# One product for both parts of the row table in a spectral analysis stage, with the row and split work dealt out anew

## The edit

In the row transform both parts of the table stand side by side in one operand of 128 columns, so that a part of x meets them in one product. PSUM then holds two sums of 64 columns for a channel (with the table's high part, and with its low part), and a chunk fills four banks in four units of 4 channels and one half of x. They are not added there: ScalarE rounds both sums into `half_dft`, VectorE subtracts the rounded first sum alone, and the column transform takes three operands (first sum rounded, second sum rounded, rest of the first) with a table of 128 columns whose two halves VectorE adds at the end. The product of two low parts is now computed as well. The shares are dealt out anew: ScalarE rounds 5 channels of 8 and POOL 3; VectorE subtracts 4 and POOL 4; moments are taken of 4 channels in every chunk and squares of the other 4. ScalarE rounds a chunk ahead. Three buffers that other stages own are borrowed for space.

```diff
--- before.py
+++ after.py
...
-    dft_parts = np.stack(split(dft), 1).reshape(2, 2, 2, P, 2 * M1).transpose(3, 0, 1, 2, 4)
+    by_rows = dft[0].reshape(H, 2, NKH, R).transpose(0, 3, 1, 2).reshape(H, 2 * M1)
+    row_table = np.concatenate(split(by_rows), 1).reshape(2, P, 2 * 2 * M1).transpose(1, 0, 2)
+    col_table = np.concatenate(split(dft), 2).reshape(2, 2, P, 2 * 2 * M1).transpose(2, 0, 1, 3)
...
-        squares = sb("squares", [P, B, NG], at=early)
-        records = sb("records", [P, B, NCH + NCH // 2, 2 * 2, 3], at=early)
-        analysis(nc, B, x, dft_parts, spec, squares, records, bank)
+        squares = w3[:].rearrange("p s a b m -> p (s a b m)").bitcast(F32)[:, 0:B * NG].rearrange("p (b g) -> p b g", b=B)
+        records = sb("records", [P, B, STAT * NCH, 2 * 2, 3], at=early)
+        analysis(nc, B, x, row_table, col_table, spec, squares, records, bank, w5, spec_parts)
...
-        half_dft = sb("half_dft", [P, 2, 2, R, C, 2, NKH], F16)
-        t_parts = sb("t_parts", [P, 2, 2, 2, 2 * M1], F16)
-        x_squared = [sb(f"x_squared{n}", [P, 2, GROUP * W], mybir.dt.bfloat16) for n in range(CHG - 1)]
+
+
+        half_dft = sb("half_dft", [P, 2, 2, R, C, 2 * NKH], F16)
+        half_low = [v.rearrange("p (q c n) -> p q c n", q=R, c=C) for v in (
+            w5[:].rearrange("p s a b m -> p (s a b m)")[:, 0:R * C * 2 * NKH],
+            spec_parts[:].rearrange("p c f -> p (c f)"))]
+        t_rows = sb("t_rows", [P, 2, 2 * 2 * M1], F16)
+        t_cols = sb("t_cols", [P, 2, 2, 2 * 2 * M1], F16)
+        x_squared = [sb(f"x_squared{n}", [P, 2, GROUP * W], mybir.dt.bfloat16) for n in range(CHG - STAT)]
...
-        POOL_CH = GROUP
+
+        UNITS = 2 * 2
+        PER_IMAGE = NCH * UNITS
+        HIGH_CH = CH - 3
+        LOW_CH = CH - 4
 
         def channels(v, first, end):
             return v[:, :, first:end, :].rearrange("p h c x -> p h (c x)")
 
-        def recorded(k):
-
-            return [(CHG - 1, k)] + ([(CHG - 2, NCH + k // 2)] if k % 2 else [])
-
-        def rows_out(k, part, xh):
-            return half_dft[:, part, xh, :, CH * k:CH * (k + 1), :, :].rearrange("p q c r g -> p c q (r g)")
-
-        def rows_in(k, xh):
-            return bank[2 * (k % 2) + xh][:, :].rearrange("p (c q n) -> p c q n", c=CH, q=R)
+        def unit_channels(k, u):
+            return slice(CH * k + CH // 2 * (u // 2), CH * k + CH // 2 * (u // 2 + 1))
...
         def _(pe):
-            pe.sem_inc(rows_done, NCH)
+            pe.sem_inc(rows_done, PER_IMAGE)
             pe.sem_inc(cols_done, 1)
-            pe.wait_ge(tables_loaded, 16)
+            pe.wait_ge(tables_loaded, 32)
+
+            def rows(b, k):
+                pe.wait_ge(low_ready, b * NCH + (k + 1))
+                pe.wait_ge(pool_low_ready, b * NCH + (NCH + k + 1))
+                for u in range(UNITS):
+                    half, xh = u // 2, u % 2
+                    pe.wait_ge(rows_low, b * PER_IMAGE + (k * UNITS + u + 1))
+                    for n in range(CH // 2):
+                        c = CH // 2 * half + n
+                        for yh in range(2):
+                            for xp in range(2):
+                                last = nc.tensor.matmul(
+                                    bank[u][:, 4 * M1 * n:4 * M1 * (n + 1)],
+                                    parts[k][:, xp, yh, c, P * xh:P * (xh + 1)], t_rows[:, yh, :],
+                                    start=(yh == 0 and xp == 0), stop=(yh == 1 and xp == 1))
+                    last.then_inc(rows_done, 1)
+
+            def columns(b):
+
+                pe.wait_ge(rows_low, b * PER_IMAGE + (UNITS + PER_IMAGE))
+                pe.wait_ge(cols_summed, b + 1)
+                for g in range(NKH):
+                    todo = [(xh, r, part) for xh in range(2) for r in range(2) for part in range(3)]
+                    for n, (xh, r, part) in enumerate(todo):
+                        rows_of = half_dft[:, xh, part] if part < 2 else half_low[xh]
+                        last = nc.tensor.matmul(bank[UNITS + g // 4][:, 4 * M1 * (g % 4):4 * M1 * (g % 4 + 1)],
+                                                rows_of[:, :, :, NKH * r + g].rearrange("p q c -> p (q c)"),
+                                                t_cols[:, r, xh, :], start=(n == 0), stop=(n == len(todo) - 1))
+                last.then_inc(cols_done, 1)
 
             def image(b, first):
                 for k in range(NCH):
-                    pe.wait_ge(low_ready, b * NCH + (k + 1))
-                    pe.wait_ge(pool_low_ready, b * NCH + (NCH + k + 1))
-
-                    pe.wait_ge(rows_low, b * NCH + (k + 1))
-                    for c in range(CH):
-                        for xh in range(2):
-                            out = bank[2 * (k % 2) + xh][:, 2 * M1 * c:2 * M1 * (c + 1)]
-                            todo = [(yh, xp, tp) for yh in range(2) for xp, tp in ((0, 0), (0, 1), (1, 0))]
-                            for n, (yh, xp, tp) in enumerate(todo):
-                                last = nc.tensor.matmul(out, parts[k][:, xp, yh, c, P * xh:P * (xh + 1)],
-                                                        t_parts[:, 0, tp, yh, :].rearrange(
-                                                            "p (r g q) -> p q r g", r=2, q=R), start=(n == 0),
-                                                        stop=(n == len(todo) - 1))
-                    last.then_inc(rows_done, 1)
+                    rows(b, k)
                     if k == 0 and not first:
                         columns(b - 1)
-
-            def columns(b):
-
-                pe.wait_ge(rows_low, b * NCH + (2 + NCH))
-                pe.wait_ge(cols_copied, b + 1)
-                for g in range(NKH):
-                    out = bank[4][:, 2 * M1 * g:2 * M1 * (g + 1)]
-                    todo = [(xh, r, hp, tp) for xh in range(2) for r in range(2) for hp, tp in ((0, 0), (0, 1), (1, 0))]
-                    for n, (xh, r, hp, tp) in enumerate(todo):
-                        last = nc.tensor.matmul(out, half_dft[:, hp, xh, :, :, r, g].rearrange("p q c -> p (q c)"),
-                                                t_parts[:, r, tp, xh, :], start=(n == 0), stop=(n == len(todo) - 1))
-                last.then_inc(cols_done, 1)
 
             image(0, True)
             with pe.Fori(1, B) as b:
@@ -303,96 +314,115 @@
                 for k in range(NCH):
                     pool.wait_ge(chunk_loaded[k], b * 32 + 32)
 
-                    pool.wait_ge(rows_done, b * NCH + (k + 1))
+                    pool.wait_ge(rows_done, b * PER_IMAGE + (k + 1) * UNITS)
                     pool.sem_inc(pool_waited, 1)
-                    nc.gpsimd.tensor_copy(channels(parts[k][:, 0], CH - POOL_CH, CH),
-                                          channels(tile[k], CH - POOL_CH, CH)).then_inc(pool_high_ready, 1)
+                    nc.gpsimd.tensor_copy(channels(parts[k][:, 0], HIGH_CH, CH),
+                                          channels(tile[k], HIGH_CH, CH)).then_inc(pool_high_ready, 1)
+                    pool.wait_ge(high_ready, b * NCH + (k + 1))
                     pool.wait_ge(pool_high_ready, b * NCH + (k + 1))
-                    nc.gpsimd.tensor_tensor(*(channels(v, CH - POOL_CH, CH) for v in (
+                    nc.gpsimd.tensor_tensor(*(channels(v, LOW_CH, CH) for v in (
                         parts[k][:, 1], tile[k], parts[k][:, 0])), ALU.subtract).then_inc(pool_low_ready, 1)
 
         @block.scalar
         def _(act):
-            act.sem_inc(cols_copied, 1)
             act.sem_inc(squares_ready, NCH)
-
-            def take_rows(b, k):
-                act.wait_ge(rows_done, b * NCH + (NCH + k + 1))
-                for xh in range(2):
-                    last = nc.scalar.activation(rows_out(k, 0, xh), rows_in(k, xh), ACT.Copy)
-                last.then_inc(rows_high, 1)
-
-            def take_spectrum(b):
-                act.wait_ge(cols_done, b + 2)
-                nc.scalar.activation(spec[:, b, :, :, :].rearrange("p g r f -> p (g r f)"), bank[4][:, :],
-                                     ACT.Copy).then_inc(cols_copied, 1)
 
             def high(b, k):
                 act.wait_ge(chunk_loaded[k], b * 32 + 32)
 
-                act.wait_ge(rows_done, b * NCH + (k + 1))
-                nc.scalar.activation(channels(parts[k][:, 0], 0, CH - POOL_CH), channels(tile[k], 0, CH - POOL_CH),
+                act.wait_ge(rows_done, b * PER_IMAGE + (k + 1) * UNITS)
+                nc.scalar.activation(channels(parts[k][:, 0], 0, HIGH_CH), channels(tile[k], 0, HIGH_CH),
                                      ACT.Copy).then_inc(high_ready, 1)
 
-            def image(b, first):
+            def take_rows(b, k):
+                for u in range(UNITS):
+                    act.wait_ge(rows_done, b * PER_IMAGE + (PER_IMAGE + k * UNITS + u + 1))
+                    nc.scalar.activation(
+                        half_dft[:, u % 2, :, :, unit_channels(k, u), :].rearrange("p t q c n -> p c (t q) n"),
```

(127 more changed lines are left out.)

## The computation

```python
def _gn(v, G=16, eps=1e-5):
    ...
    return ((g - m) / jnp.sqrt(s + eps)).reshape(v.shape)
...
# layer 0
x = x + _L0_conv_ref(_gn(x), L0_conv_weights_real, L0_conv_weights_imag)
# layer 1
x = x + _L1_conv_ref(_gn(x), L1_conv_coeff_real, L1_conv_coeff_imag, L1_conv_proj)
# layer 2
x = x + _L2_conv_ref(_gn(x), L2_conv_W, L2_conv_b)
# layer 3
x = x + _L3_conv_ref(_gn(x), L3_conv_weight)
```

## Baseline

| | before |
|---|---|
| time, median of 3 (lowest, highest) | 4888.45 us (4886.78, 4891.25) |
| profiled execution: time, span | 4890.27 us, 4888.4 us |
| busy share PE / DVE / ACT / POOL | 93% / 59% / 62% / 11% |
| analysis stage | until about 537 us |

### One profiled run, no edit

The page is one execution under the profiler, slowest core; times in us unless marked ns, Lnnn a source line. Parts: engine busy times, 40 slices in busy tenths (PEclk is TensorE's granted clock), DMA queues, the critical chain, the costliest instruction groups (busy, mean ns, idle before and its releaser), DMA issues.

```text
span 4888.4 us, 215250 instructions
## 1 busy us (share of the span) xinstructions
PE 4555.3 (93%) x90444; PEld 3925.5 (80%) x90444; DVE 2894.2 (59%) x4989; ACT 3041.5 (62%) x5078; POOL 532.3 (11%) x840
## 2 busy tenths in 40 slices
PE   7899583799999999999999999999999999999999
PEld 7898561678888888888888888888888888888877
DVE  7877696565656565656565656565555555555631
ACT  7877463456666666666666666666666666666655
POOL 5555240000000000000000000000000000000000
PEclk8888655799999999999999999999999999999999
DMA  9888214132323232323232222323232323131312
GB/s 294 258 259 261 84 43 121 39 86 52 96 51 93 55 91 58 85 64 78 70 76 72 73 75 67 81 63 86 59 90 55 94 50 98 46 102 37 97 24 58
DMA packets 509772, 445.17 MB, mean 91 GB/s; under 512 B 104288, under 2 KB 506336, under 8 KB 508768
## 3 DMA queue, kind: packets, MB, share of 16 engines
q1 hardware_dynamic: 508832, 431.81, 32.6%
HBM read 289.05 MB, written 142.61 MB: 88 GB/s over the span
## 4 chain that ended last, share of the span: by engine, by line
PE 79%; issue 2%; DVE 1%; ACT 1%; SPq 0%; DMA 0%; DVEq 0%; ACTq 0%
PE bank L1171 75%; PE bank L1152 3%; PE bank L1141 1%; DVE x L1571 1%; ACT x L1470 0%; DVE n L1581 0%; DVE wave L1559 0%; ACT wave L1413 0%; SPq L141 0%; SPq L1056 0%; DMA x<-x_in 0%; SPq L132 0%; PE bank L1232 0%; PE bank L1239 0%; DMA spec_parts<-spectrum_dram 0%
## 5 line engine op out<-in xcount | busy, mean ns | idle before, releaser
L1171 PE MATMUL bank<-x,w 64*64 64x512 f16 x40320 | 2562.7, 378 | 1.5 <-ACT x L1456 1.3
L1171 PEld LDWEIGHTS bank<-x,w 64*64 64x64 f16 x40320 | 1807.3, 105 | 284.3 <-issue 25.6
L1470 ACT ACTIVATE x<-bank,const 64x256 f32<-64x256 f32 x1792 | 888.0, 496 | 681.1 <-PE bank L1171 662.7
L1571 DVE TENSOR_TENSOR x<-bank,x 64x256 f32<-64x256 f32 x2048 | 865.4, 423 | 741.4 <-PE bank L1152 707.9
L1171 PE MATMUL bank<-n,w 64*64 64x387 f16 x24768 | 1235.6, 328 | 33.7 <-issue 33.7
L1171 PEld LDWEIGHTS bank<-n,w 64*64 64x64 f16 x24768 | 1011.1, 106 | 169.7 <-issue 45.2
L1152 PE MATMUL bank<-waves_sb,wave 64*64 64x256 f16 x7680 | 1101.4, 268 | 0.0
L1152 PEld LDWEIGHTS bank<-waves_sb,wave 64*64 64x64 f16 x7680 | 802.9, 190 | 27.8 <-issue 0.4
L1595 DVE BATCH_NORM_STATS2 records_early<-x x576 | 312.9, 556 | 499.2 <-ACT x L1444 268.0
L1420 ACT ACTIVATE n<-x,rstd_b 128x512 f16<-128x512 f32 (+1 forms) x512 | 370.8, 724 | 334.3 <-DVE x L1571 334.3
L1366 POOL COPY x<-x (+2 forms) x512 | 93.2, 212 | 3359.5 <-ACT x L1444 3347.2
(11 more groups left out here) (165 smaller groups left out, 3273.0 us busy)
## 6 DMA issues: line engine op xcount, KB each, us to landing
x_chunk<-x_in SPq DMA_DIRECT2D x128, 1024.0 KB, 7.7
x<-x_in SPq DMA_DIRECT2D x1024, 128.0 KB, 2.7
y_out<-x SPq DMA_DIRECT2D x1024, 128.0 KB, 2.2
spec_parts<-spectrum_dram SPq DMA_DIRECT2D x256, 32.0 KB
coeff<-coeff_r_in SPq DMA_DIRECT2D x8, 512.0 KB, 3.8
coeff<-coeff_i_in SPq DMA_DIRECT2D x8, 512.0 KB, 4.6
spectrum_dram<-spec SPq DMA_DIRECT2D x16, 256.0 KB, 3.2
spectrum_dram<-diagonal SPq DMA_DIRECT2D x16, 256.0 KB, 3.4
```

The source lines that it names most:

```text
L1171: return nc.tensor.matmul(out[halves(j), 0:rows * width], w[halves(r), wh, a, b, halves(j ^ (s & 1))], src[halves(r), row + a:row + a + ro ...
L1470: last = nc.scalar.activation(place[HALF * h:HALF * (h + 1), 2 * (s % 2):2 * (s % 2) + 2, xi:W:2], src[out_of, h], ACT.Identity, bias=cons ...
L1571: last = nc.vector.tensor_tensor(x2[u % 2][HALF * xi:HALF * (xi + 1), h:ROWS:2, :], bank[4 + u % 2][half, :].rearrange("p (j w) -> p j w", ...
```

## Forecast, written ahead of the run

POOL was to bound the analysis stage, ending near 521 us; with 18 us behind it about 540 against 537.6 us. Adding 8 us for ScalarE waits and about 1 us in mixing gave +10 us: 4898 us, range 4866 to 4930.

## Timing with the edit

The kernel needs nearly the same time, 0.27% more.

| | before | changed |
|---|---|---|
| time, median (lowest, highest), 11 runs each | 4889.76 us (4885.84, 4891.25) | 4904.01 us (4899.97, 4906.55) |
| profiled execution: time, span | 4890.27 us, 4888.4 us | 4906.55 us, 4904.8 us |
| analysis stage ends (first POOL instruction behind it) | 537.6 us | 549.0 us |

The ratio is 1.0027, 95% interval 1.002 to 1.0035: slower by 14.3 us. Of the 16.4 us between the spans, 11.4 us lie in the analysis stage. A few us between two kernels can therefore not be laid to the stage without the time at which the stage ended.

The account below looks back on a forecast made before the run.

Parts of the forecast that it names:

- TensorE is relieved, from about 27 to 20 us an image at the high clock: Analysis stage: 480 products become 352; if 128 columns fit into about 56 ns, TensorE falls from 27 to 20 us.
- POOL takes the lead with 8.0 us a chunk: Analysis stage: POOL's rounding 1.56 us, subtraction 4.28, hand-overs 0.14 and being held up make 8.0 us, 64 chunks 511 us.
- The hold: POOL's subtraction in each chunk: VectorE's subtraction holds it up by two thirds of 3.0 us.
- 8 us for waits on ScalarE: Analysis stage: 8 us added, an estimate, for images in which POOL waits for ScalarE's rounding of the last chunk.
- The reason given for those waits: ScalarE's wait for the column transform, longer at the low clock, delays its rounding of the last chunk.
- The tail: Behind POOL's last chunk: last row products, take-over, last column transform and sums, together an estimated 18 us.
- About 1 us in mixing: Mixing, outside the analysis stage, changes by about 1 us.
- The way to the other side: VectorE's subtraction mostly falls into POOL's own waits: about 7.4 us a chunk, kernel 4868 us; faster was given 0.30.

## Looking back

### Why the prediction was right

The kernel became 14.3 us slower, 4904.01 against 4889.76 us; the forecast was 10 us slower with a range of 4866 to 4930 us. **The main cause is that POOL and VectorE cannot do their subtractions and POOL's rounding at the same time.** Taking turns makes 7.7 us of POOL's 5.6 us a chunk, and the change gave POOL twice the subtraction and half as much rounding again. The numbers that show it: with VectorE's subtraction cut to 8 columns of 256 and POOL's work whole, the kernel took 4840.9 us, 63 us less; with POOL's subtraction cut in the same way and VectorE's work whole, 4844.1 us, 60 us less; with about 4.3 us an image of VectorE's work taken away that does not meet POOL's (half of the moments), 4900.8 us, 3 us less with a stage that ended no earlier, and VectorE's subtraction stretched from 3.77 to 4.59 us to fill the gap. The 60 us are not the price of the turns alone, since each of the two runs also leaves out work; what they show is that neither engine's own work ends the stage.

Point by point:

- *TensorE is relieved, from about 27 to 20 us an image at the high clock.* Right in kind. TensorE's busy share of the stage fell from 90% to 72%. A row product of 128 columns takes 58.6 ns at 2.4 GHz (64 in 3.75 us) against about 56 ns for one of 64 columns, so the doubled width was nearly free there. The relief did not shorten the stage: with rounding and subtraction shared as before and the new products the kernel took 4894.7 us, level with before (ratio 1.0009, 0.9999 to 1.0019), and its stage ended 7 us later than before. VectorE, which also takes the moments of more channels, was 95% busy there.
- *POOL takes the lead with 8.0 us a chunk.* Right, a little too high: 1.46 us rounding, 4.07 us subtraction, 2.07 us of being held up, 0.1 us between: 7.70 us in three chunks of four. The hold was forecast at 2.0 us, two thirds of that of before. It was forecast for POOL's subtraction and fell on its rounding.
- *8 us for waits on ScalarE.* Mis-sized. 64 chunks took 523 us (10.79 to 533.77), 8.17 us each, so the waits added 30 us to 64 x 7.70 = 493 us. POOL waited 66 us in all, but in the chunk with the long wait its rounding is not held up, which saves about 33 us. Together the two terms were forecast as 519 us: the first was 18 us too high, the second 22 us too low. That they nearly cancel is luck.
- *The reason given for those waits, the column transform delaying ScalarE's rounding of the last chunk.* The wait is where it was put, but removing it pays nothing. Rounding two chunks ahead left the kernel at 4904.7 us; rounding chunk four alone earlier moved the wait to the next image's first chunk and cost 37 us; leaving out 88 of the 96 column products gave 4910.3 us, with 22 us less of waiting and POOL's rounding held up in all four chunks. A likely reading, not shown as such, is that POOL meets this wait because it runs ahead of the others. What exactly closes the image at 32.7 us (523 / 16) instead of 4 x 7.70 = 30.8 us was not isolated. The order of the engines' queues has a part in it (the 37 us); whether TensorE's clock has one, no run tells.
- *The tail.* Forecast 18 us from POOL's last chunk to the end of the stage, measured 15.3 us. The stage ended at 549.0 us, against 548 us forecast with the 8 us.
- *About 1 us in mixing.* From the end of the stage to POOL's first instruction in the spatial stage both kernels take 381.4 to 381.5 us, so mixing changed by 0.1 us. The stage explains 11.4 us; the 3 to 5 us that remain lie in the spatial stage, which the change does not touch and whose time differs by as much between runs, and were not traced to an instruction.
- *The way to the other side, VectorE's subtraction falling into POOL's waits.* It does so in one chunk of four (POOL's rounding 1.46 us). In the others POOL had no waits to offer, because its new share had used them up. By the prediction's own terms 7.4 us a chunk gives about 4861 us (64 x 0.58 us less than 4898 us) and not 4868 us.

Before, the same clash was there: POOL's 2.14 us subtraction took 5.13 us when it met VectorE's. POOL then also waited for loads and products for 208 us of the stage:

```profile
L308 POOL CAST x_parts<-x_chunk 128x1024 f16<-128x1024 f32 x64 | 125.5, 1961 | 208.4 <-DMA x_chunk<-x_in 152.1 <-PE bank L274 56.2
```

That the clash cost little there is argued and not shown, since no run took it out of the kernel before. The shares were moved to an engine that looked 55% to 58% busy, but part of its free time was already spoken for by another engine's instructions.

The Trainium skill, page "SBUF — State Buffer", section "🔬 SBUF: two separate sides", says that GpSimd (POOL) and VectorE share one pair of ports, and that of a VectorE instruction with two SBUF inputs and a GpSimd instruction that reads SBUF the one that starts first holds the pair for its whole length while the other is blocked. The trace agrees: one rounding of POOL's takes 1.46 us alone and 3.53 us against VectorE's subtraction of two SBUF operands, and VectorE's 64-element subtraction took 0.2 us alone and 2.5 us in the mean against POOL.

### What to carry to other kernels

Before moving work to POOL, compare the spread of one group's durations, not its mean and not the engine's busy share: 1.46 and 3.53 us for the same instruction is a wait that the profile books as work. Count two engines that take turns as one resource, here 1.46 + 4.07 + 2.07 us a chunk and 0.1 us between, and check that its sum stays under the pace of the stage. And when a wait is removed and the time stays, see which instruction of unchanged size grew.

### What the runs showed of the hardware

- Waiting for the other engine stands in the duration: with VectorE's subtraction cut to 64 elements and POOL's work whole, it has 0.2 us as its shortest, 2.6 us as its median and 3.8 us as its longest time. No wait for POOL is listed for it.
- VectorE's moments and its subtraction of an SBUF from a PSUM operand did not stretch POOL's work: POOL's subtraction stayed at 4.07 to 4.14 us while they ran.
- A row product of 128 columns cost 58.6 ns at full clock (64 in 3.75 us) and 91 to 100 ns in a stretch granted 0.50, the 1.2 GHz level (22 in 2.0 us and 24 in 2.4 us, in the run with most column products left out). One of 64 columns cost 53 to 56 ns at either level.
- The granted clock did not follow the amount of work in one direction: with most column products left out the granted clock from 100 to 500 us was 0.81 instead of 0.91, while from the kernel before to the changed one it rose from 0.84 to 0.91 as TensorE's busy share fell from 90% to 72% (300 to 500 us).
